# Causal attention in fp32: ScalarE clips and lessens the rows of the shortest query group, whose score tiles take one PSUM bank each

**Profiler page.** How to read it: one execution, slowest core, us unless ns; L and a number is a source line. 1 busy time by engine, 2 the same in 40 slices (tenths; PEclk the granted TensorE clock), 3 DMA queues, 4 the chain that set the end, 5 groups by cost and what they waited for, 6 DMA issues and landing times. The chain is left out here.

```text
span 3817.9 us, 122938 instructions
## 1 busy us (share of the span) xinstructions
PE 3611.7 (95%) x51200; PEld 2270.9 (59%) x51200; DVE 2769.0 (73%) x5593; ACT 1655.8 (43%) x3138; POOL 846.5 (22%) x1486
## 2 busy tenths in 40 slices
PE   7999999999999999989999999999999999999998
PEld 4555555555555555556666666666666666666666
DVE  4444444444444443279999999999999999999996
ACT  3222222222222222136666655665565555655655
POOL 1333333333333333311111111111111111111110
PEclk9999999999999999989999999999999999999999
DMA  3111100111011000232222222223222223222221
GB/s 104 34 33 33 33 32 29 33 33 33 27 33 33 27 25 28 64 94 66 68 67 69 69 69 80 77 77 91 65 80 75 78 74 90 62 79 80 80 77 39
DMA packets 111304, 223.33 MB, mean 58 GB/s; under 512 B 8160, under 2 KB 85472, under 8 KB 102624
## 3 DMA queue, kind: packets, MB, share of 16 engines
q1 hardware_dynamic: 110816, 216.19, 19.3%
HBM read 165.70 MB, written 50.47 MB: 57 GB/s over the span
## 5 line engine op out<-in xcount | busy, mean ns | idle before, releaser
L807 ACT ACTIVATE probs<-ps_attn 128x512 f32<-128x512 f32 x2176 | 1182.1, 595 | 808.1 <-PE ps_attn L955 806.0
L973 PE MATMUL ps_attn<-probs,vx 128*32 128x128 f32 x17408 | 831.6, 277 | 15.3 <-issue 11.1
L955 PE MATMUL ps_attn<-ident,rows 64*128 64x64 f32 x17408 | 785.5, 230 | 29.0 <-issue 14.7
L878 DVE TENSOR_SCALAR rows<-rows,row_max 128x1664 f32<-128x1664 f32 (+15 forms) x1024 | 801.3, 783 | 0.0
L955 PEld LDWEIGHTS ps_attn<-ident,rows 64*128 64x128 f32 x17408 | 639.9, 139 | 257.0 <-issue 138.9
L800 POOL TENSOR_SCALAR_AFFINE_SELECT rows<-rows 128x128 f32<-128x128 f32 x1024 | 302.2, 295 | 1809.3 <-DVE rows L878 1809.3
L441 DVE TENSOR_TENSOR act<-ps,silu_w 128x512 f32<-128x512 f32 x256 | 175.2, 689 | 641.2 <-POOL silu_w L238 641.2
L973 PEld LDWEIGHTS ps_attn<-probs,vx 128*32 128x32 f32 x17408 | 460.1, 110 | 226.2 <-issue 21.6
L238 POOL TENSOR_TENSOR silu_w<-silu,weightT 128x512 f32<-128x512 f32 x256 | 339.2, 1325 | 1066.1 <-ACT silu L312 1065.3
L869 DVE CUSTOM_DVE_ANT_0 rows<-ps_attn,early 128x640 f32<-128x640 f32 (+7 forms) x512 | 452.0, 883 | 29.4 <-PE ps_attn L932 29.1
L869 DVE CUSTOM_DVE_ANT_0 rows<-ps_attn,factor 128x640 f32<-128x640 f32 (+7 forms) x512 | 452.2, 883 | 16.7 <-PE ps_attn L932 16.4
(11 more groups left out here) (105 smaller groups left out, 2952.6 us busy)
## 6 DMA issues: line engine op xcount, KB each, us to landing
early<-table SPq DMA_DIRECT2D x32, 1024.0 KB, 19.3
factor<-table SPq DMA_DIRECT2D x32, 1024.0 KB, 19.1
q_parts<-early SPq DMA_DIRECT2D x96, 128.0 KB
k_parts<-early SPq DMA_DIRECT2D x96, 128.0 KB
early<-q_parts SPq DMA_DIRECT2D x32, 384.0 KB
early<-k_parts SPq DMA_DIRECT2D x64, 192.0 KB
qx<-q_parts SPq DMA_DIRECT2D x32, 384.0 KB
kx<-k_parts SPq DMA_DIRECT2D x64, 192.0 KB
```

The source lines that it names most:

```text
L807: nc.scalar.activation(dst, src, func, scale=scale).then_inc(t_read, 1)
L878: nc.vector.tensor_scalar(row, row, 0.0, top[:, s % NTOP:s % NTOP + 1], ALU.max, ALU.subtract).then_inc(row_done, 1)
L955: last[h] = nc.tensor.transpose(bank_of("half", (j, h))[:, at:at + HALF], rows[q][own, r, k * P:(k + 1) * P], ident[own, own])
L973: last = mm(ps[a * QW:(a + 1) * QW, ACC, q * P:(q + 1) * P].rearrange("p (h c) -> p h c", h=2), vx[u % 2][:, k, :], probs_of(c, a), start= ...
```

**Starting point.**

- median of 3: 3824.33 us (3824.33 to 3826.51)
- profiled execution: 3819.74 us, its span 3817.9 us
- PE busy: 3611.7 us (95%)
- DVE busy: 2769.0 us (73%)
- ACT busy: 1655.8 us (43%)
- POOL busy: 846.5 us (22%)
- ACT function table loads by lines of the attention: 1, of 1283 ns

**Reference program.**

```python
# x: (4, 2048, 256), 16 heads of 16; all fp32
q, k, val = proj(Wq), proj(Wk), proj(Wv)
R_hat = (1 + exp(v)) / (1 + exp(v - w * abs(i - j)))      # per head
scores = relu(q @ k.T) * R_hat
scores = where(causal, -inf, scores)
attn = softmax(scores / sqrt(16))
ctx = attn @ val
out = x + ctx @ Wo + bo + ffn(xn)
```

**Patch.** ScalarE, instead of VectorE, makes max(row, 0) - row_max for the four tiles of group 0 of each unit: a Relu in place as soon as the tile is scaled, and some chunks later an Identity with a bias that is the negated maximum, which one small Copy with scale -1 makes for the four tiles together. GpSimd's mask and TensorE's transposes of these rows wait for `clipped` in place of `row_done`. Score tiles of group 0 take one PSUM bank of the four instead of two, and a slot's matmuls wait for the last reader of its own banks. The pacing table leaves out VectorE's second pass for these tiles. The core of the diff:

```diff
+SBANKS = 4
-        unused = sb("unused", [P, NTOP])
+        less_top = sb("less_top", [P, 2, QUAD])
+        ACT_QUADS = (0,)
+        by_act = [n for n, (u, q, r) in enumerate(tiles) if q in ACT_QUADS]
+        clipped_at = {n: i + 1 for i, n in enumerate(by_act)}
...
+        for n in by_act:
+            u, q, r = tiles[n]
+            relu_at, less_at = ((-5, -3, -1, 1), (3, 5, 7, 9)) if q == 0 else ((11, 13, 15, 17), (19, 21, 23, 23))
+            relu_after.setdefault(max(first_chunk[u] + relu_at[r], 1), []).append(n)
+            less_after.setdefault(first_chunk[u] + less_at[r], []).append(n)
         for s, (n, k0, kn) in enumerate(slots):
-            second = SECOND_WORK + (k0 + kn) // 2 if ends_tile(s) else 0
+            second = SECOND_WORK + (k0 + kn) // 2 if ends_tile(s) and n not in clipped_at else 0
...
+        bank_at, freed_by, held_by, bank = {}, {}, {}, 0
+        for s, (n, k0, kn) in enumerate(slots):
+            width = 1 if tiles[n][1] == 0 else SBANKS // 2
+            bank_at[s] = bank
+            freed_by[s] = max(held_by.get(i, -1) for i in range(bank, bank + width))
+            held_by.update({i: s for i in range(bank, bank + width)})
+            bank = (bank + width) % SBANKS
...
-                pool.wait_ge(row_done, n + 1)
+                if n in clipped_at:
+                    pool.wait_ge(clipped, clipped_at[n])
+                else:
+                    pool.wait_ge(row_done, row_done_at[n])
...
+            def negate(n):
+                s = slot_of[n] - QUAD + 1
+                act_e.wait_ge(scaled, s + QUAD)
+                nc.scalar.activation(less_top[:, (clipped_at[n] - 1) // QUAD % 2, :], top[:, s % NTOP:s % NTOP + QUAD], ACT.Copy, scale=-1.0).then_inc(negated, 1)
+
+            def relu(n):
+                u, q, r = tiles[n]
+                row = rows[q][:, r, 0:(QUAD * q + r + 1) * P]
+                act_e.wait_ge(scaled, slot_of[n] + 1)
+                nc.scalar.activation(row, row, ACT.Relu).then_inc(relu_done, 1)
+
+            def less_max(n):
+                u, q, r = tiles[n]
+                i = clipped_at[n] - 1
+                row = rows[q][:, r, 0:(QUAD * q + r + 1) * P]
+                act_e.wait_ge(negated, i // QUAD + 1)
+                act_e.wait_ge(relu_done, i + 1)
+                nc.scalar.activation(row, row, ACT.Identity, bias=less_top[:, i // QUAD % 2, r:r + 1]).then_inc(clipped, 1)
...
+                for n in less_after.get(c, ()):
+                    less_max(n)
+                for n in relu_after.get(c, ()):
+                    relu(n)
+                    if tiles[n][2] == QUAD - 1:
+                        negate(n)
...
             def less_max(s):
                 n, k0, kn = slots[s]
                 u, q, r = tiles[n]
+                if n in clipped_at:
+                    return
...
-                if s >= 2:
-                    pe.wait_ge(scaled, s - 1)
+                if freed_by[s] >= 0:
+                    pe.wait_ge(scaled, freed_by[s] + 1)
...
-                        last = mm(ps[a:a + QW, 2 * (s % 2) + i, 0:wd], qx[u % 2][:, at:at + QW], kx[u % 2][:, k:k + wd], start=True, stop=True)
+                        last = mm(ps[a:a + QW, bank_at[s] + i, 0:wd], qx[u % 2][:, at:at + QW], kx[u % 2][:, k:k + wd], start=True, stop=True)
...
-                    if blocks[0][2] == 0:
-                        pe.wait_ge(row_done, n + 1)
+                    if blocks[0][2] == 0 and n in clipped_at:
+                        pe.wait_ge(clipped, clipped_at[n])
+                    elif blocks[0][2] == 0:
+                        pe.wait_ge(row_done, row_done_at[n])
```

More of the change, by code:

```diff
@@ L616, in attention @@
         t_psum, t_read = sem("t_psum"), sem("t_read")
+        negated, relu_done, clipped = sem("negated"), sem("relu_done"), sem("clipped")
         pv_done, o_done = sem("pv_done"), sem("o_done")
@@ L645, in attention @@
         ends_tile = lambda s: s + 1 == NS or slots[s + 1][0] != slots[s][0]
+        ACT_QUADS = (0,)
+        by_act = [n for n, (u, q, r) in enumerate(tiles) if q in ACT_QUADS]
+        clipped_at = {n: i + 1 for i, n in enumerate(by_act)}
+        row_done_at = {n: i + 1 for i, n in enumerate(n for n in range(len(tiles)) if n not in clipped_at)}
+        slot_of = {n: s for s, (n, k0, kn) in enumerate(slots)}
+        relu_after, less_after = {}, {}
+        for n in by_act:
[3 more added lines that the diff above has]
+            less_after.setdefault(first_chunk[u] + less_at[r], []).append(n)
         pace = [0]
         for s, (n, k0, kn) in enumerate(slots):
-            second = SECOND_WORK + (k0 + kn) // 2 if ends_tile(s) else 0
+            second = SECOND_WORK + (k0 + kn) // 2 if ends_tile(s) and n not in clipped_at else 0
             pace.append(pace[-1] + SLOT_WORK + kn + second)
+        bank_at, freed_by, held_by, bank = {}, {}, {}, 0
[5 more added lines that the diff above has]
+            bank = (bank + width) % SBANKS
         def row_free(s):
@@ L868, in scale @@
                 f = f[:, at_k0::-1] if at_k0 == kn - 1 else f[:, at_k0:at_k0 - kn:-1]
-                nc.vector.tensor_tensor_reduce(out=rows[q][:, r, k0:k0 + kn], in0=ps[:, 2 * (s % 2):2 * (s % 2) + 2, :].rearrange("p a b -> p (a b)")[:, 0:kn],
+                nc.vector.tensor_tensor_reduce(out=rows[q][:, r, k0:k0 + kn], in0=ps[:, bank_at[s]:bank_at[s] + -(-kn // G), :].rearrange("p a b -> p (a b)")[:, 0:kn],
                                                in1=f, scale=1.0, scalar=top[:, (s - 1) % NTOP:(s - 1) % NTOP + 1] if k0 else 0.0,
```

**Predicted.** The prediction took VectorE to bound the attention stage, with TensorE a close second. VectorE's relief of 97.7 us, counted at about two thirds, gave 65 us: 3824 - 65 = 3759 us, between 3728 and 3798.

**Outcome.** The kernel needs nearly the same time, 0.3% less.

| | before | after | ratio (95% interval) |
|---|---|---|---|
| median, on one chip | 3824.33 us | 3811.53 us | 0.997 (0.9959 to 0.998) |
| span of the profiled execution | 3817.9 us | 3808.6 us | |
| DVE busy | 2769.0 us | 2707.8 us | |
| ACT busy | 1655.8 us | 1851.3 us | |
| PE busy | 3611.7 us | 3606.1 us | |

The change is faster by 12.8 us, where 65 us were forecast. VectorE did lose work: 61.2 us of busy time. The span became only 9.3 us shorter. Part of the 12.8 us goes with the granted TensorE clock: its mean over an execution was 0.992 or 0.993 in all nine of the change, and 0.985 to 0.993 in 27 of the kernel before, measured beside the experiments. The one of these at 0.993 took 3814.65 us, the three of the change at 0.993 took 3804.63 to 3811.27 us.

The account below looks back on a forecast made before the run.

Parts of the forecast that it names:

- VectorE sets the pace before, with TensorE close behind: Attention stage: VectorE bounds a unit of 33.3 us, busy 972.0 of 1000 us; TensorE is a close second limit.
- 31.7 us a unit: Attention stage: what TensorE would need per (batch, head) unit without its wait for VectorE to free a score slot.
- The relief of 97.7 us: Four L878 passes per unit leave VectorE: 281 + 349 + 415 + 482 ns = 1.53 us, over 64 units.
- the one-bank tiles cost nothing: Score tiles of group 0: one-bank tiles loosen waits and cost nothing; no size was given.
- ScalarE's passes fit beside the exponentials: Attention stage: a pair period of 1.96 us leaves some 0.77 us beside two exponentials for ScalarE's passes.
- 3.8 us a unit: ScalarE's added work: 1.76 us, twice, plus at most 0.3 us, lifting it from 19.9 to 23.7 us a unit.
- two thirds of the relief, 65 us: Whole kernel: about two thirds of 97.7 us arrives, as level engines wait more and ScalarE's passes delay some transposes.

**Why the prediction was wrong.**

The main cause: the change's new pacing table places two score slots of each unit one pair of chunks (eight transposed blocks for each pair) later in TensorE's fixed order, and VectorE waits for them. With just these two slots put back, the changed kernel took 3766.2 us instead of 3811.5: 45 us of the forecast 65 were lost there. The time before was 3824.3 us.

- **The step that failed: what the change moves.** The prediction counted VectorE's passes, ScalarE's passes and the banks, and left out the line of the diff that drops the second pass from the pacing table. That line is no instruction, but it decides where TensorE's score matmuls stand. A shift of 0.4 chunk was rounded up to a pair, and VectorE's start of group 3's fourth tile came 0.65 us later and that of group 0 0.41 us later, in every unit, while taking the passes away, with the one-bank tiles, had brought 1.09 us. With the table of before the changed kernel took 3780.0 us.
- **That VectorE sets the pace before, with TensorE close behind: right.** From 2400 to 3400 us VectorE is busy 972.0 of 1000. For TensorE alone 31.7 us a unit was forecast, and when VectorE's second pass was left out of the kernel before for all tiles, it took 3729.1 us, by its trace 31.8 us a unit.
- **The relief of 97.7 us: too large.** It added up the durations of VectorE's four passes on group 0, 1.53 us a unit. VectorE's instructions overlap: before, the 128-column pass took 281 ns, but the next instruction started 200 ns after it, as two lines of VectorE's timeline of the kernel before show (start us, us):

```profile
1858.02 0.28 DVE L878 TENSOR_SCALAR rows<-rows,row_max 128x128 f32<-128x128 f32 x1
1858.22 0.55 DVE L869 CUSTOM_DVE_ANT_0 rows<-ps_attn,early 128x384 f32<-128x384 f32 x1
```

  In this unit the four passes take 0.20 + 0.27 + 0.40 + 0.40 = 1.27 us from start to start, 81 us over 64 units, and VectorE's busy time fell by 61.2 us in all. The Trainium skill says of this, in "Perfetto Trace Analysis", section "Optimizing Scalar/DVE Operations", that the data-access overhead of each instruction is about twice as long in a profile as on the engine, because the half that acknowledges the write overlaps with the next instruction. The trace agrees in kind: some 80 ns of three of the four passes lie under the instruction behind them.
- **That the one-bank tiles cost nothing: right, but they were also counted as bringing nothing.** They carry the gain. Without the second pass on group 0, VectorE's multiplications there follow each other at 0.34 to 0.62 us in the changed kernel; with two slots of two banks it waits 0.66 us there for TensorE's refill before the next slot. With the table of before and two banks for every tile the changed kernel took 3835.0 us, 0.2% above the kernel before, against 3780.0 with one-bank tiles. The kernel before without these passes, with nothing added and two banks, took 3815.3. The second pass had been the time in which TensorE refilled a slot.
- **That ScalarE's passes fit beside the exponentials: right for this change.** Leaving them all out of the changed kernel gave 3810.7 us, no gain. Forecast were 3.8 us a unit; added up in the same way, by durations, they are 312 + 419 + 527 + 642 ns for the four Relus, 428 + 509 + 617 + 722 for the four with a bias and 215 for the negation, 4.4 us. ScalarE's busy time rose by less, 195.5 us or 3.1 us a unit, as its instructions overlap too. In the Trainium skill, "ScalarE: Activation LUTs", section "What ACT_TABLE_LOAD costs", a per-partition bias adds about 93 ns to an activation. The trace agrees: 80 to 116 ns between the two kinds at equal length.
- **That two thirds of the relief, 65 us, would arrive: near for the kernel with the two slots put back, but in part by luck.** That kernel gained 59 us (ratio 0.9839; 3759/3824 is 0.983). The relief under the two thirds was 81 us and not 97.7, and some 14 us of the 59 go with another slot, which the new table places earlier. In the change as it is, waits took back 46.0 us of the 61.2 us freed: VectorE's idle time ahead of its multiplications rose from 53.0 to 99.0 us.

It stays open how much ScalarE's passes cost once the two slots are in place. With two banks and the old table they cost some 20 us: 3835.0 us with them, 3815.3 us without.

**What to carry to other kernels.**

Where an engine's order is fixed when the program is built, a change of a cost table is a change of the kernel: compare the order of the two programs place by place before summing durations, and look for pieces that crossed a rounding boundary. Work taken from a bottleneck engine is worth its start-to-start time, and only if the next input is ready that much earlier; a pass that goes away may have been what hid the refill of a buffer, so look at the buffers first. When a saving of tens of microseconds does not arrive, add up the idle time ahead of the relieved engine's instructions before and after: its growth says how much was lost and who ended it.

**What the runs showed of the hardware.**

GpSimd's mask of a 128-column block took 295 ns on average before, 351 ns in the changed kernel, and 293 ns in the changed kernel without ScalarE's passes. The longer mean goes with ScalarE's passes on the rows; what causes it was not looked into. TensorE's weight loads waited 14.0 us for these masks before and 15.2 us in the changed kernel.

The granted TensorE clock fell from 2.4 to 1.2 GHz for stretches of 3.4 us, at times just behind waits of TensorE in group 0. In the kernel before (waits from TensorE's timeline; then busy us of the engines from 3052.3 to 3055.6 us, with the granted clock, 0.50, third from the end):

```profile
3050.40 0.56 PE L932 MATMUL ps_attn<-early 128*32 128x256 bf16 x8 [0.45 <-DVE row_max L869]
3052.15 0.56 PE L932 MATMUL ps_attn<-early 128*32 128x512 bf16 x4 [0.97 <-DVE row_max L869]
3052.30:3055.60 3.30, 3.30 (x52) 2.05 (x48) 2.28 (x7) 1.09 (x2) 0.88 (x3) 0.50 0.13 53
```

Between 1690 and 3800 us the clock fell nine times in the kernel before, four of them behind such a pair of waits; sixteen times in the change with the old table and two banks, ten of them so; and three times in the change itself, with one-bank tiles, behind idle times of 2.10 to 2.72 us that no wait explains. Most such pairs of waits had no fall behind them, so that they alone don't decide it. In 14 executions of the kernel before on one chip the time went from 3814.65 us at a mean clock of 0.993 to 3839.99 us at 0.985.
